# Rounding of the feed-forward weights with six load, four rounded and four finished-slice buffers

### What is the reference?

```python
def fake_quant_weight(w, bits=8):
    qmax = 2.0 ** (bits - 1) - 1
    scale = jnp.max(jnp.abs(w)) / qmax
    wq = jnp.clip(jnp.round(w / scale), -qmax - 1, qmax) * scale
    return w + jax.lax.stop_gradient(wq - w)
...
def step(h, inp):                       # 2048 times, h is (b, 1024)
    x_t, z_t = inp
    pred_x = h @ Wr.T + br
    error = x_t - pred_x
    h_new = decay_factor * h + one_minus * (z_t * error)
    return (h_new, h_new)
...
h = _layernorm(x) * (1 + ca) + sa
x = x + ga * _L0_attn_ref(h, ...)       # z = sigmoid(h @ Wg.T + bg), the scan, layer norm, @ Wo.T + bo
h = _layernorm(x) * (1 + cb) + sb
x = x + gb * _L0_ffn_ref(h, ...)        # gelu(h @ Wq_fc.T + low rank) @ Wq_proj.T + low rank
```

### What does the change do?

The rounding gets six buffers for loaded slices, four for rounded ones and four for finished ones. The new ones lie in `tmpo`, in the second half of `x1`, in `tma` and in `actT`. A load is issued six positions ahead of the one at which it was issued, the transposes and the copy out come two positions later, and the store comes eight positions after the slice's own. The first feed-forward users of the borrowed buffers wait for the stores.

The diff:

```diff
@@ -21,6 +21,7 @@
 NCH = L // 128
 LAG = 2
 NR = 6
+NQ, NQR, NQS = 6, 4, 4
 
 WO_AT, ATT_AT = 1, 20
 Z_AT = (17, 19, 21, 23, 25, 27, 30, 32)
@@ -418,13 +419,18 @@
     qb = h3[:, 4096:6144]
     qst = h3[:, 6144:8192]
     mxc = h3[:, 4096:4352].bitcast(F32)
+    qbuf = [qload[:, 0:D], qload[:, D:2 * D], tmpo[:, 0:D], tmpo[:, D:2 * D], x1[:, 2 * D:3 * D], x1[:, 3 * D:4 * D]]
+    sbuf = [qst[:, 0:D], qst[:, D:2 * D], actT[:, 0:D], actT[:, D:2 * D]]
+    rbuf = [qb[:, 0:D], qb[:, D:2 * D], tma[:, 0:D], tma[:, D:2 * D]]
 
     s_nh, s_cs, s_ya, s_y, s_mm = S("s_nh"), S("s_cs"), S("s_ya"), S("s_y"), S("s_mm")
     s_dp, s_tr = S("s_dp"), S("s_tr")
     s_gx = [S(f"s_gx{i}") for i in range(NB)]
     s_gs, s_gm, s_gn, s_gt, s_ge = S("s_gs"), S("s_gm"), S("s_gn"), S("s_gt"), S("s_ge")
     s_zmm, s_zev, s_u, s_uv = S("s_zmm"), S("s_zev"), S("s_u"), S("s_uv")
-    s_qml, s_qld, s_qout = ([S(f"{n}{i}") for i in range(2)] for n in ("s_qml", "s_qld", "s_qout"))
+    s_qml = [S(f"s_qml{i}") for i in range(2)]
+    s_qout = [S(f"s_qout{i}") for i in range(NQS)]
+    s_qld = [S(f"s_qld{i}") for i in range(NQ)]
     s_wl = [S(f"s_wl{i}") for i in range(NR)]
     s_red, s_mxd, s_qft, s_qfv, s_qfb, s_qbc, s_gbs = (
         S("s_red"), S("s_mxd"), S("s_qft"), S("s_qfv"), S("s_qfb"), S("s_qbc"), S("s_gbs"))
@@ -525,8 +531,8 @@
                 sy.wait_ge(s_pmm, FC * cm + im - FC + 1)
             sy.wait_ge(s_wl[n % NR], 16 * (n // NR))
         if n == 0:
-            sy.wait_ge(s_qout[0], 16 * 32)
-            sy.wait_ge(s_qout[1], 16 * 32)
+            for q in range(NQS):
+                sy.wait_ge(s_qout[q], 16 * 16)
         sy.dma_start(wring[:, (n % NR) * D:(n % NR + 1) * D],
                      wqfc_h.ap()[i, :, :] if i < FC else wqpr_h.ap()[i - FC, :, :]).then_inc(s_wl[n % NR], 16)
 
@@ -537,25 +543,25 @@
         sy.dma_start(qload[:, (g % 2) * D:(g % 2 + 1) * D], gran_src(g)).then_inc(s_qml[g % 2], 16)
 
     def q_load_sync(sy, g):
-        if g >= 2:
-            sy.wait_ge(s_wq, g - 1)
-            sy.wait_ge(s_qld[g % 2], 16 * (g // 2))
-        else:
+        if g >= NQ:
+            sy.wait_ge(s_wq, g - NQ + 1)
+            sy.wait_ge(s_qld[g % NQ], 16 * (g // NQ))
+        elif g < 2:
             sy.wait_ge(s_red, 128)
             sy.wait_ge(s_qml[g], 16 * 32)
-        sy.dma_start(qload[:, (g % 2) * D:(g % 2 + 1) * D], gran_src(g)).then_inc(s_qld[g % 2], 16)
+        sy.dma_start(qbuf[g % NQ], gran_src(g)).then_inc(s_qld[g % NQ], 16)
 
     def q_store_sync(sy, g):
         sy.wait_ge(s_qev, g + 1)
-        if g >= 2:
-            sy.wait_ge(s_qout[g % 2], 16 * (g // 2))
-        src = qst[:, (g % 2) * D:(g % 2 + 1) * D]
+        if g >= NQS:
+            sy.wait_ge(s_qout[g % NQS], 16 * (g // NQS))
+        src = sbuf[g % NQS]
         if g < FC:
-            sy.dma_start(wqfc_h.ap()[g, :, :], src).then_inc(s_qout[g % 2], 16)
+            sy.dma_start(wqfc_h.ap()[g, :, :], src).then_inc(s_qout[g % NQS], 16)
         else:
             r, qf = (g - FC) // 4, (g - FC) % 4
             sy.dma_start(wqpr_h.ap()[8 * qf:8 * (qf + 1), :, 128 * r:128 * (r + 1)].rearrange("j p c -> p j c"),
-                         src.rearrange("p (j c) -> p j c", j=8)).then_inc(s_qout[g % 2], 16)
+                         src.rearrange("p (j c) -> p j c", j=8)).then_inc(s_qout[g % NQS], 16)
 
     def main_sync(sy):
         gate_sync(sy, 0)
@@ -571,13 +577,10 @@
                 if w == 0 and po % 2 and po < 125:
                     max_sync(sy, (po + 3) // 2)
                 if w == 1:
-                    for g in granules(po):
+                    for g in granules(po + 6):
                         q_load_sync(sy, g)
-                        if g >= 3:
-                            q_store_sync(sy, g - 3)
-                    if po == 127:
-                        for g in range(61, 64):
-                            q_store_sync(sy, g)
+                    for g in granules(po - 8):
+                        q_store_sync(sy, g)
                 if po in (GX_AT + 6, GX_AT + 9) and 0 <= c + 1 < NCH:
                     out_x_sync(sy, c + 1, (po - GX_AT - 6) // 3)
                 if c < 0:
@@ -680,8 +683,8 @@
         rstd_gpsimd(gp, sy_).then_inc(s_ym, 1)
 
     def round_gpsimd(gp, g):
-        q = qload[:, (g % 2) * D:(g % 2 + 1) * D]
-        gp.wait_ge(s_qld[g % 2], 16 * (g // 2 + 1))
+        q = qbuf[g % NQ]
+        gp.wait_ge(s_qld[g % NQ], 16 * (g // NQ + 1))
         if g == 0:
             gp.wait_ge(s_qbc, 1)
         gp.tensor_scalar(q, q, IFC if g < FC else IPR, RND, op0=ALU.mult, op1=ALU.add).then_inc(s_qr, 1)
@@ -896,16 +899,16 @@
         sc.wait_ge(s_qr, g + 1)
         if g == 0:
             sc.wait_ge(s_mxd, 1)
-        if g >= 2:
-            sc.wait_ge(s_qtr, g - 1)
-        sc.activation(qb[:, (g % 2) * D:(g % 2 + 1) * D], qload[:, (g % 2) * D:(g % 2 + 1) * D], AF.Identity,
+        if g >= NQR:
+            sc.wait_ge(s_qtr, g - NQR + 1)
+        sc.activation(rbuf[g % NQR], qbuf[g % NQ], AF.Identity,
                       bias=NRND).then_inc(s_wq, 1)
 
     def round_evac_scalar(sc, g):
         sc.wait_ge(s_qtr, g + 1)
-        if g >= 2:
-            sc.wait_ge(s_qout[g % 2], 16 * (g // 2))
-        sc.activation(qst[:, (g % 2) * D:(g % 2 + 1) * D],
+        if g >= NQS:
+            sc.wait_ge(s_qout[g % NQS], 16 * (g // NQS))
+        sc.activation(sbuf[g % NQS],
                       ps_pb[:, (1 + g % 2) * D:(2 + g % 2) * D], AF.Identity, bias=Z).then_inc(s_qev, 1)
 
     def ln2_sums_scalar(sc, c, b):
@@ -928,6 +931,9 @@
         sc.wait_ge(s_at, 2 * c + b + 1)
         if c:
             sc.wait_ge(s_fmm, FC * c)
+        else:
+            for q in range(NQS):
+                sc.wait_ge(s_qout[q], 16 * 16)
         for k in range(KC):
             ac = sc.activation(actT[:, k * 256 + b * 128:k * 256 + (b + 1) * 128],
                                ps_fb[:, b * D + k * 128:b * D + (k + 1) * 128],
@@ -977,8 +983,8 @@
             if c:
                 sc.wait_ge(s_pmm, FC * c)
             else:
-                sc.wait_ge(s_qout[0], 16 * 32)
-                sc.wait_ge(s_qout[1], 16 * 32)
+                for q in range(NQS):
+                    sc.wait_ge(s_qout[q], 16 * 16)
         sc.activation(h3[:, j * 256:(j + 1) * 256], ps_f[:, (j % 2) * 512:(j % 2) * 512 + 256], AF.Gelu,
                       scale=MFC, bias=bfc_fm[:, j:j + 1]).then_inc(s_gelu, 1)
 
@@ -997,7 +1003,7 @@
                 if w == 1:
                     for g in granules(po - 3):
                         round_scalar(sc, g)
-                    for g in granules(po - 5):
+                    for g in granules(po - 7):
                         round_evac_scalar(sc, g)
                 if c >= 1 and po < 4:
                     out_scalar(sc, c - 1, po)
@@ -1095,7 +1101,7 @@
             te.wait_ge(s_qev, g - 1)
         for k in range(KC):
             tr = te.transpose(ps_pb[:, (1 + g % 2) * D + k * 128:(1 + g % 2) * D + (k + 1) * 128],
-                              qb[:, (g % 2) * D + k * 128:(g % 2) * D + (k + 1) * 128], id_b[:])
+                              rbuf[g % NQR][:, k * 128:(k + 1) * 128], id_b[:])
             if k == KC - 1:
                 tr.then_inc(s_qtr, 1)
 
@@ -1203,7 +1209,7 @@
         gate = w + 1 < NCH and (po in TG_AT or po in ZS)
         rest = w >= LAG and (WO_AT <= po < WO_AT + 16 or po in (T2_AT, T2_AT + 1, LF_AT)
                              or FC_AT <= po < FC_AT + FCN or PR_AT <= po < PR_AT + PRN)
-        return gate or rest or (w == 1 and len(granules(po - 5)) > 0)
+        return gate or rest or (w == 1 and len(granules(po - 7)) > 0)
 
     def spare_tensor(te, t):
 
```

### Where does the old version spend its time?

The page is one execution under the profiler, slowest core; times in us unless marked ns, Lnnn a source line. Parts: engine busy times, 40 slices in busy tenths (PEclk is TensorE's granted clock), DMA queues, the critical chain, the costliest instruction groups (busy, mean ns, idle before and its releaser), DMA issues.

```text
span 4311.1 us, 187833 instructions; the slowest of 8 cores (4298.8 to 4311.1 us)
## 1 busy us (share of the span) xinstructions
PE 3885.1 (90%) x77584; PEld 2383.4 (55%) x77990; DVE 3093.8 (72%) x16681; ACT 1378.4 (32%) x2322; POOL 821.5 (19%) x1264
## 2 busy tenths in 40 slices
PE   6758887799999999999999999999999999999996
PEld 1225555565555656565656565656565656565653
DVE  1239977677777777777777777777777777777760
ACT  1043045541524242423333242424151415021213
POOL 1211013320303030212121212112121212010212
PEclk9869999999999999999999999999999999999998
DMA  7414447813241414132323233232232332323235
GB/s 205 153 34 149 136 140 213 207 36 111 71 119 65 118 66 116 67 115 75 109 82 98 93 89 102 83 105 80 84 100 82 101 90 84 93 83 98 77 109 171
DMA packets 227266, 453.74 MB, mean 105 GB/s; under 512 B 55664, under 2 KB 56304, under 8 KB 223280
## 3 DMA queue, kind: packets, MB, share of 16 engines
q1 hardware_dynamic: 221312, 416.14, 31.8%
q0 software_dynamic: 5104, 25.55, 2.2%
HBM read 407.56 MB, written 33.55 MB: 102 GB/s over the span
## 4 chain that ended last, share of the span: by engine, by line
PE 69%; DVE 10%; ACT 5%; issue 4%; DMA 2%; ACTq 2%; POOL 1%; POOLq 1%; DVEq 0%; SPq 0%
PE ps_sc L1044 40%; PE ps_f L1159 12%; PE ps_p L1184 10%; DVE s_tp L781 3%; PE ps_p L1119 3%; DVE uv_st L783 3%; ACT actT L932 2%; DVE h L736 2%; PE ps_f L1164 1%; PE ps_f L1123 1%; DMA h<-W_fc 1%; DMA h<-W_proj 1%; ACTq L893 1%; ACTq L884 1%; DVE uv_st L791 1%
## 5 line engine op out<-in xcount | busy, mean ns | idle before, releaser
L1044 PE MATMUL ps_sc<-wrT,uv_st 128*2 128x256 bf16 x65504 | 2154.1, 273 | 115.8 <-DVE uv_st L783 85.7
L1044 PEld LDWEIGHTS ps_sc<-wrT,uv_st 128*2 128x2 bf16 x65504 | 1375.3, 84 | 899.2 <-DVE uv_st L783 704.1
L781 DVE STREAM_TRANSPOSE s_tp<-ps_sc 128x160 f32<-128x160 f32 x2047 | 715.4, 349 | 584.7 <-PE ps_sc L1044 584.3
L1159 PE MATMUL ps_f<-actT,wring 128*128 128x256 bf16 x4096 | 597.2, 275 | 1.0 <-DMA wring<-wqfc_h 1.0
L783 DVE TENSOR_TENSOR_SCAN uv_st<-s_tp,s_cst 128x10 bf16<-128x10 f32 x4094 | 545.7, 175 | 70.3
L791 DVE TENSOR_TENSOR_SCAN uv_st<-s_tp,s_cst 128x6 bf16<-128x6 f32 x4094 | 515.1, 167 | 69.7
L982 ACT ACTIVATE h<-ps_f,bfc_fm,vecs 128x256 bf16<-128x256 f32 x512 | 288.5, 563 | 850.9 <-PE ps_f L1164 850.8
L789 DVE STREAM_TRANSPOSE s_tp<-ps_sc 128x96 f32<-128x96 f32 x2047 | 545.7, 267 | 0.0
L1184 PE MATMUL ps_p<-wring,h 128*128 128x512 bf16 x1777 | 472.0, 380 | 43.8 <-issue 42.4
L1159 PEld LDWEIGHTS ps_f<-actT,wring 128*128 128x128 bf16 x4096 | 360.6, 98 | 162.5 <-issue 125.7
L775 DVE TENSOR_TENSOR ps_sc<-uv_st,ps_sc 128x32 f32<-128x32 bf16 x2047 | 399.2, 195 | 65.6
(11 more groups left out here) (187 smaller groups left out, 2640.0 us busy)
## 6 DMA issues: line engine op xcount, KB each, us to landing
wring<-wqfc_h SPq DMA_DIRECT2D x512, 256.0 KB, 2.8
wring<-wqpr_h SPq DMA_DIRECT2D x512, 256.0 KB, 2.7
h<-W_fc SPq DMA_DIRECT2D x64, 512.0 KB, 4.0
h<-W_proj SPq DMA_DIRECT2D x64, 512.0 KB, 4.1
wmodf<-wmod POOLq DMA_DIRECT2D x24, 1024.0 KB, 7.4
xg<-x SPq DMA_DIRECT2D x32, 512.0 KB, 5.7
x<-x SPq DMA_DIRECT2D x32, 512.0 KB, 7.2
out<-x SPq DMA_DIRECT2D x32, 512.0 KB, 2.9
```

The source lines that it names most:

```text
L781: ve.transpose(s_tp[:, 16:16 + 32 * KA], ps_sc[:, o:o + 32 * KA])._wait_ge(s_mm, t).then_inc(s_tr, 1)
L1044: mm = te.matmul(ps_sc[32 * j:32 * j + 2, o:o + 256], uv_st[:, yk:yk + 17:16], wrT[:, k * D + 256 * j:k * D + 256 * (j + 1)], start=(k == ...
L1159: te.matmul(o, wring[:, (n % NR) * D + k * 128:(n % NR) * D + (k + 1) * 128], actT[:, k * 256:(k + 1) * 256], start=(k == 0), stop=False, ...
```

### How long did it take before?

| | |
|---|---|
| three timed runs | 4322.73, 4474.6 and 4513.31 us (median 4474.6) |
| the profiled execution, its own time | 4312.67 us |
| its span, slowest core | 4311.1 us |
| granted clock of TensorE, mean, all cores | 0.980 to 0.981 |
| TensorE busy | 90% of the span |
| VectorE busy | 72% |
| ScalarE busy | 32% |
| GpSimd busy | 19% |
| data moved, core 4 | 453.74 MB, mean 105 GB/s |
| chain that ended last | TensorE 69%, of it the recurrence matmuls 40%; VectorE 10%; ScalarE 5% |

### What did the forecast say?

Load latency in a loop was taken to slow chunk w=1's rounding; elsewhere the matmul, transpose and scan chain. 54 us less 15 and 8 left about 30, so from 4312.67 (profiled) and 4322.73 us (timed) to 4286 us, range 4260 to 4318.

### Faster or slower?

The edit saved 1.0% of the run time.

| | before | after |
|---|---|---|
| timed executions at the full granted clock | 4322.73, 4319.33 us | 4279.03, 4276.28 us |
| ratio of these | | 0.990, 95% interval 0.9857 to 0.9942 |
| median of all four executions | 4398.66 us | 4406.23 us |
| span of the slowest core, profiled | 4311.1 us | 4277.5 us |
| mean span of the eight cores | 4304.8 us | 4272.4 us |

The kernel is about 43 us faster by the timed executions, 33.6 us by the spans of the profiled ones. Eight later executions of the kernel before with every core at a granted clock of 0.977 or more took 4314.86 to 4323.92 us, and one such of the kernel after 4276.92 us, which puts the gain at about 40 us. In two of the four executions of each kernel one or both dies ran at a lower granted clock (0.84 to 0.94 on these dies after the change), which lifts the medians of all four and is left out of the comparison.

A forecast was written before the change was run, and what follows sets the result against it.

The forecast's parts named there:

- the gate stretch: Eight gate evacuations in the rounding: 41.1 us for 14 steps, 25.6 us at full pace; 15 us counted as not won.
- the queues: DMA queues in the rounding's second half: busy 0.78, 0.97 at 1.83 us a step; next limit with W_proj stores, 8 us off.
- the load's latency lay in a loop: Rounding in chunk w=1: a load is issued only once its buffer has been rounded; six buffers take its latency out.
- full pace: Steps at 1.83 us, as behind the rounding; 106 steps at this pace would give back 54 us.
- TensorE waits less for ScalarE: In the rounding, later transposes and copies let TensorE wait less for ScalarE; no size of its own given.
- The way to a slower time: Sync engine's in-order waits delay loads, TensorE waits on crowded queues: slice 5.3 us, about 4405 us; over 2% slower 0.02.

### Why was the prediction right and where it missed?

The prediction was 4286 us, with a range of 4260 to 4318 us, for an execution with the granted clock of before. Such executions took 4279.03 and 4276.28 us, in the range and 7 to 10 us faster than forecast. The step that failed is the range: it took one granted clock for every execution and had no term for a lower one, and the median of all four executions, 4406.23 us (4398.66 us before the change), lies outside it. What lowers the clock stays open; it happened with both kernels. In the sum itself two of the terms taken off the gain did not hold as they were argued: the gate stretch, put at 15 us and measured at 10.3 us, and the queues, put at 8 us, which no run shows as a limit.

**The main cause was named rightly.** The prediction said that the load's latency lay in a loop, because a load was issued only when its buffer had been rounded. This is the main cause of the gain. With six load buffers and loads issued six positions ahead, and all else as before, the stretch from the first to the last scaling of a slice on GpSimd fell from 249.4 to 221.3 us; the whole change made it 213.4 and 209.6 us in two executions. With two load buffers, loads at their own positions and all the rest of the change it stayed at 250.3 us. With six load buffers in that same kernel and nothing else altered it was 217.7 us: the number of load buffers alone is worth 32.6 us there. With two load buffers and the rest of the change the trace shows rounds of load 4.22 us, scale 1.15 us, round 1.16 us, 6.9 us for two slices and more where the load took longer; at 63 intervals in 249.4 us a slice took 3.96 us on average, while the recurrence at its full pace of 1.83 us a step, with a slice to every 1.69 steps, leaves 3.1 us for it. The Trainium skill, page "DMA: Bandwidth & Descriptors", section "Anatomy of one DMA — SWDGE (gpsimd) path", has the time of a DMA as about 2 us plus its bytes over 436 GB/s; that is an estimate of 3.2 us for 512 KB, on another issue path than these loads took. The fastest loads of both traces took 3.2 us and the median one 4.6 us before, so the loads that set the loop were slower than that estimate.

**"TensorE waits less for ScalarE" was right, but it follows the loads.** TensorE's waits for a rounded slice were 31.8 us as the mean of the cores before; with the six load buffers and earlier loads alone they fell to 15.4 us, and after the whole change none is left. With the later transposes and four rounded and four finished buffers, but two load buffers, TensorE's waits for ScalarE (rounded slices and copies out) were still 29.1 us, and the time did not move. The finished buffers come into play only once the loads run: with six load buffers and two finished ones ScalarE waited 19.1 us for stores, with four finished ones 0. The stretch went from 221.3 to 217.1 us, one execution each, which is about as much as it moves between two executions of one kernel.

**The 15 us of the gate stretch were mis-sized.** The prediction held that the eight gate evacuations, 41.1 us for 14 steps against 25.6 us at full pace, would stay as they were, since ScalarE's work and order there do not change. They took 35.9 us, so 10.3 us stayed and about 5 us came back. The 41 us had waits for late slices in them: with two load buffers and the rest of the change they took 39.1 to 42.3 us by core, with six load buffers and earlier loads alone 35.9 to 36.6 us.

**The 8 us for the queues had about the right size by luck.** The prediction took the queues as the next limit in the W_proj half, at a share of 0.97. From 700 to 800 us the share was 0.85 to 0.89 by core, and from 750 to 800 us it reached 0.96 (core 2), and still no scaling waited for a load on any core. Beside the gate stretch 6.7 us of the gain at full pace stayed out, near the 8 us of the forecast; 1.8 us of them are stops of TensorE whose cause is open. Storing W_proj as rows of 2 KB and not in pieces of 256 bytes lowered the main queue's share on core 5 from 83.4% to 72.7%, but the stretch was 209.2 us against 209.6 and 213.4 us for the unchanged stores. The Trainium skill, page "DMA: Bandwidth & Descriptors", section "Specifications", gives 512 bytes as the least transfer for full rate. The trace agrees so far that the queues are lighter and the stores land sooner with long rows (median 4.3 to 4.7 us, and 5.4 to 6.0 us in pieces, core 5); no run shows it as a limit of this kernel.

**The sum, redone.** At full pace the 63 intervals between slices, 1.6875 steps each, at 1.83 us a step are 194.5 us, 54.9 us less than before. The changed kernel took 213.4 and 209.6 us in two executions, 211.5 us in the mean. Of the 17.0 us that stayed, 10.3 us are the gate stretch, 1.8 us (3.0 and 0.5) are stops of TensorE inside a step's matmuls for which the profile shows no wait, and 4.9 us are not split further; TensorE's waits for copies out of its two PSUM buffers, 5.3 us a core in the first trace, lie in these 17 us too. So 54.9 - 17.0 = 37.9 us came back, where the prediction had about 30. The difference of about 8 us fits the 7 to 10 us by which the forecast was too slow.

**The way to a slower time did not come.** It had the sync engine's in-order waits holding back loads. Its issues did take longer at times (up to 3.49 us for one, 0.33 us as a rule), but with loads six positions ahead no engine waited for a load of a slice.

### What carries over to other kernels?

Where a stage has two buffers, add up the whole round of one buffer, from the issue of its load to the release after its last reader, divide by two and set it beside the pace of the chain it feeds. If it is longer, buffers in the stages behind can do nothing until that one is widened, as here, and once it is widened the next shallow stage may be the one that waits. Idle time on the engine that waits for loads is not the cost: with six load buffers and each load issued at its slice's own position GpSimd waited 64 us for loads, and that cost 4 to 8 us of the stretch, since the reader had slack; 128 us of them (the mean of the cores before) went with a stretch that was 38 us too long.

A difference of a few microseconds between two traces of two kernels is worth a second trace of the same kernel first. Here storing W_proj as whole rows seemed to win 4.2 us (213.4 to 209.2 us), as its theory had it, and a second trace of the kernel with the stores in pieces gave 209.6 us.

### What did the runs show of the hardware?

TensorE stopped inside a group of 32 matmuls that need nothing from each other, for up to 2.7 us in the stretch on core 5 and 3.1 us on core 2, with no wait that the profile shows. The sum was 3.0 and 0.5 us as the mean of the cores in two executions of the changed kernel, 1.4, 0.4 and 3.7 us in three others with six load buffers and loads issued ahead, 0.8 us with six buffers and no head start, and 0 on all 16 cores of the two executions with two load buffers. Some of these stops fall together with a long issue of a DMA by the sync engine, others do not: of the stops of 0.4 us and more, 4 of 17 overlap an issue of 0.8 us or more in the first trace of the changed kernel, and at least 14 of 22 in the execution with the largest sum (six load, two rounded and four finished buffers). The first of these traces has 64 such long issues on its eight cores. With two load buffers and the rest of the change there were 60 and no stop, but there TensorE had many idle pauses in which one could hide. So a long issue is neither needed nor enough for a stop, though in one execution most stops came with one. No run isolates the cause, nor tests whether TensorE waited for its instructions, and it stays open.
